# Expert results of a token group are added five routed units after its last unit instead of three

## The diff under test

ADDED moves by two units: 28, 29, 30, 31, 32, 36, 40 for groups 0 to 6. The table of SyncE's loads is keyed by ADDED + 2 before and by ADDED now, so the loads stay beside the same units (28, 29, 30, 31 in layer 0, and 32 and 36 too in layer 1). All else that is keyed by ADDED moves with the additions: SyncE's stores of finished groups in layer 1 (ADDED + 6), and GpSimd's `early_root` (ADDED + 1) and VectorE's `shift` (ADDED + 2) in layer 0.

```diff
     ADDED = {}
     for g in range(NG):
-        ADDED[g] = max(ADDED.get(g - 1, 0) + 1, done_units(g) + 3)
+        ADDED[g] = max(ADDED.get(g - 1, 0) + 1, done_units(g) + 5)
     IN_LOOP = (range(2), range(NG // 2 + 1))
@@ SyncE, loads of results @@
-                early = {ADDED[g] + 2: g for g in range(max(IN_LOOP[layer]) + 3) if ADDED[g] + 2 < UNITS}
+                early = {ADDED[g]: g for g in range(max(IN_LOOP[layer]) + 3) if ADDED[g] < UNITS}
```

## The computation

```python
def _L0_ffn_ref(x, gate_w, gate_b, w1, b1, w2, b2, ws1, bs1, ws2, bs2):
    xf = x.reshape(-1, DIM)
    logits = xf @ gate_w + gate_b
    top_w, top_i = jax.lax.top_k(logits, K)
    gw = jax.nn.softmax(top_w, axis=-1).astype(xf.dtype)
    combine = (gw[:, :, None] * jax.nn.one_hot(top_i, E, dtype=xf.dtype)).sum(axis=1)
    out = jnp.zeros_like(xf)
    for e in range(E):
        h = jax.nn.gelu(xf @ w1[e] + b1[e], approximate=False)
        out = out + combine[:, e:e + 1] * (h @ w2[e] + b2[e])
    shared = jax.nn.gelu(xf @ ws1 + bs1, approximate=False) @ ws2 + bs2
    return (out + shared).reshape(orig_shape)

x = x + _L0_attn_a_ref(_layernorm(x), ...)
x = x + _L0_ffn_ref(_layernorm(x), ...)      # layer 0
x = x + _L0_attn_b_ref(_layernorm(x), ...)
x = x + _L0_ffn_ref(_layernorm(x), ...)      # layer 1
```

## The kernel as it stood

| what | before |
|---|---|
| median of 3 runs | 634.68 us (632.59 to 636.75) |
| profiled execution: its own time, its span | 635.94 us, 634.2 us |
| granted TensorE clock, mean | 0.924 |
| VectorE (DVE) busy | 508.8 us, 80% |
| TensorE (PE) busy | 483.8 us, 76% |
| ScalarE (ACT) busy | 454.5 us, 72% |
| GpSimd (POOL) busy | 371.9 us, 59% |
| chain that ended last: issue, DVE, SyncE's queue, POOL, PE | 25%, 19%, 18%, 17%, 11% |
| VectorE idle until a load of `expert_results`, whole span | 15.6 us, 3 times |

### Its profile

The page is one execution under the profiler, slowest core; times in us unless marked ns, Lnnn a source line. Parts: engine busy times, 40 slices in busy tenths (PEclk is TensorE's granted clock), DMA queues, the critical chain, the costliest instruction groups (busy, mean ns, idle before and its releaser), DMA issues.

```text
span 634.2 us, 13564 instructions
## 1 busy us (share of the span) xinstructions
PE 483.8 (76%) x3827; PEld 358.1 (56%) x3827; DVE 508.8 (80%) x1181; ACT 454.5 (72%) x826; POOL 371.9 (59%) x391
## 2 busy tenths in 40 slices
PE   6788217774891988999677688875998879998770
PEld 6333017762440467888566577753444669997650
DVE  5899898888884448999788699876986479997992
ACT  2688995967592758999667577847797678997650
POOL 7000093337877778777667321147787777777673
PEclk9999858996796899999989999978999999999896
DMA  8810000004334644545741115101445435547943
GB/s 267 243 39 1 1 0 1 1 22 134 94 95 114 122 106 95 98 107 103 179 97 49 61 65 135 34 26 34 135 117 122 107 89 107 103 102 140 229 133 126
DMA packets 116798, 60.76 MB, mean 96 GB/s; under 512 B 81332, under 2 KB 105912, under 8 KB 116728
## 3 DMA queue, kind: packets, MB, share of 16 engines
q1 hardware_dynamic: 107640, 41.14, 28.6%
q0 software_dynamic: 9088, 18.76, 10.5%
HBM read 16.29 MB, written 23.90 MB: 63 GB/s over the span
## 4 chain that ended last, share of the span: by engine, by line
issue 25%; DVE 19%; SPq 18%; POOL 17%; PE 11%; ACT 6%; DMA 3%; POOLq 0%; DVEq 0%; ACTq 0%
POOL routed_rows L808 12%; SPq L630 11%; SPq L639 4%; SPq L628 2%; PE PA L1254 2%; DVE big L2160 2%; DMA side<-expert_results 2%; DVE side L2174 2%; ACT SC L1012 1%; PE PC L1472 1%; DVE BN L1492 1%; POOL RS L733 1%; DVE X L1697 1%; ACT big L1012 1%; DVE W L1620 1%
## 5 line engine op out<-in xcount | busy, mean ns | idle before, releaser
L857 POOL DMA_INDIRECT expert_results<-side,DG x156 | 163.1, 1046 | 58.6 <-issue 46.4
L808 POOL DMA_INDIRECT routed_rows<-big,SLQ x128 | 142.8, 1116 | 51.7 <-issue 39.4
L1472 PE MATMUL PC<-W,big 128*128 x624 | 119.0, 277 | 30.2 <-DVE side L2174 29.4
L1149 ACT ACTIVATE SC<-PA,B1T,scl 128x256 f32<-128x256 f32 x208 | 100.6, 573 | 16.4 <-PE PA L1456 12.1
L2163 DVE SCALAR_TENSOR_TENSOR big<-SC,scl,big 128x1024 f16<-128x1024 f32 x78 | 100.2, 1284 | 2.8
L1474 PE MATMUL PC<-W,big 128*128 x468 | 87.6, 222 | 0.0
L1472 PEld LDWEIGHTS PC<-W,big 128*128 128x128 f16 x624 | 58.5, 99 | 43.4 <-issue 35.6
L2160 DVE TENSOR_SCALAR big<-SC,scl 128x1024 f16<-128x1024 f32 x78 | 66.8, 856 | 5.9 <-ACT SC L1149 5.9
L1159 ACT ACTIVATE big<-PC,DG 128x128 f32<-128x128 f32 x156 | 49.8, 382 | 25.7 <-PE PC L1472 13.1
L733 POOL TENSOR_TENSOR RS<-VA,halfneg 128x4 f32<-128x4 f32 x24 | 25.3, 1055 | 64.5 <-DVE VA L1731 64.4
L2001 DVE SCALAR_TENSOR_TENSOR big<-SC,scl,big 128x1024 f16<-128x1024 f32 x32 | 41.0, 1282 | 25.2 <-ACT big L1119 24.8
(11 more groups left out here) (289 smaller groups left out, 1179.9 us busy)
## 6 DMA issues: line engine op xcount, KB each, us to landing
big<-PB SPq DMA_DIRECT2D x32, 256.0 KB, 3.3
side<-expert_results SPq DMA_DIRECT2D x16, 512.0 KB, 4.1
routed_rows<-pad_zeros SPq DMA_DIRECT2D x23, 128.0 KB
expert_results<-side,DG POOLq DMA_INDIRECT x156
X<-n_L_attn_a_hidden_states SPq DMA_DIRECT2D x2, 1024.0 KB, 7.0
W<-in_L_ffn_w SPq DMA_DIRECT2D x1, 2048.0 KB, 8.5
routed_rows<-big,SLQ POOLq DMA_INDIRECT x128, 2.6
out_x<-X SPq DMA_DIRECT2D x8, 256.0 KB
```

Of the source, the lines that this page charges most:

```text
L808: pool.indirect_dma_start(routed, bass.IndirectOffsetOnAxis(ap=SLQ[:, slot, t, c:c + 1], axis=0), XHL[:, slot, t, c, :].bitcast(I32), None ...
L857: pool.indirect_dma_start(results, bass.IndirectOffsetOnAxis(ap=DG[:, k, r, 0:1], axis=0), YT[:, k, r, :], None).then_inc(result_stored[k] ...
L1149: ins = act.activation(HF[:, k % 3, b * RU:(b + 1) * RU], up_out(k, b), ACT.Gelu, scale=INV1, bias=B1T[:, bass.ds(b1_at + b, 1)])
L1472: last = pe.matmul(both, hh, W2[:, :, at], start=(b == 0), stop=(b == HB - 1))
```

## A guess before measuring

The prediction took VectorE to pace both loops, with every engine nearly full. From 634.7 us it took 7.9 us for the two load waits and added 1.0 us of cost: 627.8 us, range 625.0 to 632.5.

## Measured

New time over old: 0.9894, so faster.

The kernel after takes 627.45 us (median of 4, 626.52 to 629.02) against 634.01 us of the kernel before on the same chip (median of 4): ratio 0.9894, 95% interval 0.9853 to 0.9934. Timed again later it took 626.40 us beside 633.29 us (ratio 0.9887, interval 0.9849 to 0.9924).

What follows compares the result with a forecast made beforehand.

Steps and rivals of the forecast that it cites:

- All of the wait reaches the end: Both layers' loops: VectorE is the pacer from the first addition to the last units, so nearly all of 7.9 us counts.
- Two layers, 7.9 us: VectorE's waits for the first load of expert results, 4.1 us in layer 1 and 3.8 us in layer 0, both go.
- 1.0 us given back: About 0.5 us lost per layer: SyncE's steps with loads exceed 2.64 us, and group 2's load waits for group 0's addition.
- The way to a loss that it named: SyncE, held behind additions, issues rows and tails late and TensorE starves; each layer gives back 4 us and more, 636 us.

## Looking back

### Why the prediction was right

The forecast was 627.8 us (634.7 - 7.9 + 1.0) and the kernel took 627.45 us, 6.6 us less than the 634.01 us of before.

**Main cause.** In each layer's loop VectorE stood idle before the first addition until the load of the results had landed: 3.79 us in layer 0 and 4.13 us in layer 1. With the additions two units later VectorE computes two more units, 5.3 us, while the load flies, and both waits are gone in the profiled execution (a second trace of this kernel has 0.23 us left in layer 1). The stretch from the result of unit 26, the last ahead of the first addition before the change, to that of unit 38, the last, got shorter by 3.84 and 4.12 us. With the loads moved two units as well, the kernel took 633.44 us against 633.19 us of before, and waits of 4.91 and 5.15 us were back. So the distance between load and addition is the cause, not the place of the additions.

**All of the wait reaches the end.** The prediction took VectorE to be the pacer from there on. That held: the differences over the stretch equal the waits within 0.05 us, and in nine traces with waits from 0 to 5.15 us the stretch less the waits stays at 37.3 to 37.5 us in layer 0 and 35.6 to 35.8 us in layer 1. The change in layer 0 alone gave 3.3 us and in layer 1 alone 3.7 us by the ratios (2.6 and 3.3 us by the medians), which add up to the whole within their intervals.

**Two layers, 7.9 us.** The size taken for layer 0, 3.8 us from a load that took 4.05 us from issue to landing, was 3.79 us in VectorE's rows, and 4.13 us for layer 1 was read there. Both are right for the profiled execution of before, which at 635.94 us was 1.9 us above the median. With the additions three units behind, two other traces have less: 3.12 us in an unchanged layer 0, and 3.28 us and then 0.37 us in an unchanged layer 1, 6.8 us in all. That is near the 6.6 us by which the medians differ, and the 6.9 us when they were timed again. One trace each isn't enough to call it shown, but it is the likely reason why the medians gained less than the profiled pair.

**1.0 us given back.** The prediction took off 0.5 us per layer, because SyncE's steps with a load in them (2.86 us) are longer than VectorE's 2.64 us, and because the load of group 2 has to wait for group 0 to be added. No such cost was found. VectorE kept 2.64 us from unit to unit through the steps with the loads, and the load of group 2 went out 6.4 us ahead of its addition, which didn't wait. By the profiled pair the two loops gave 7.96 us, all of the waits. That the sum hit 627.8 us is thus partly luck: two waits read from one execution in which they were long, less a cost that wasn't there.

**The way to a loss that it named.** It said that SyncE, held behind the additions at the loads of later groups, might issue the rows of later units and their tails (gates and destinations) late. After the change SyncE is held a little (1.5 us at the load of group 2 in layer 1, 580.72 to 582.27), and neither the units' results nor the additions of groups 2 to 4 wait for it. Two units further, additions seven behind with the loads where they were, the kernel took 641.77 us: SyncE issued nothing for 6.4 us, and VectorE was idle for 3.6 to 3.9 us at each of three units of layer 1. With six it took 626.59 us. So the mechanism is real, and its cost shows in the time between one and two units beyond the change. With the loads of group 2 and later moved along, seven behind took 625.97 us, so the held queue was the whole of that loss, with what followed from it.

The largest wait left for these loads is one that the change can't touch: 7.55 us before the last group's addition, behind the loop (7.65 us before the change), where its results are stored, loaded and added one after the other.

### What to carry to other kernels

When an engine that paces a loop waits for a load, count in loop steps how far the load is issued ahead of its use, and move the use later if the load can't go earlier. Here the program itself holds the load back: it goes out without a wait of its own, because the tail of the unit beside it already waits until the results of six units earlier are stored, and for group 0 unit 28 is the first at which that suffices. An earlier load with its own wait was not tried. The wait that the rows show is what can be won, but it should be read from more than one trace: first waits of 3.12 to 5.15 us stood in six places with the same distance in units. One step more took most of it (627.93 us), two all or nearly all. Then look at what the load's own queue waits for: with two buffers the next load waits for the addition that has been put off, and everything behind it in that queue is held. Here the gain was flat for a while (four, five and six steps within 1.5 us) and then turned into a loss in a single step (seven steps took 641.77 us, 14 us above five). If a later place is needed, move the loads that depend on the freed buffer along with it.

### What the runs showed of the hardware

A load of 512 KB from device memory landed after 4.05 us and one of 128 KB, the same rows a quarter as wide, after 2.13 us (one row of each, from two kernels). As an estimate from these two rows, that is 384 KB in 1.92 us, some 205 GB/s beside the kernel's other traffic, and about 1.5 us that would be left at no size (2.13 - 131,072 bytes / 205 GB/s). It is a rough one: behind the loop a load of 512 KB landed after 3.61 us, which would make it 266 GB/s and 1.6 us. The Trainium skill, page "DMA: Bandwidth & Descriptors", section "Anatomy of one DMA — SWDGE (gpsimd) path", puts a fixed part of about 2.0 us under each transfer of GpSimd's path and says that it doesn't scale with size. These loads go by SyncE's queue, and two sizes can't show the form of the line, so the rows here neither confirm nor contradict it.

When rows came late with seven units behind, TensorE lost clock too. The table by stage (us; busy time and instructions of TensorE, its weight loads, VectorE, ScalarE and GpSimd; granted clock; DMA share; GB/s):

```profile
572.00:584.00 12.00, 12.00 (x131) 10.96 (x130) 11.86 (x20) 11.22 (x28) 9.17 (x9) 1.00 0.70 169
584.00:596.00 12.00, 8.28 (x86) 7.22 (x85) 8.13 (x12) 5.96 (x17) 8.02 (x8) 0.98 0.51 125
596.00:608.00 12.00, 7.90 (x53) 5.73 (x50) 7.69 (x12) 4.41 (x11) 5.31 (x4) 0.73 0.34 77
```

The granted clock is 1.00 while TensorE is busy all the time and 0.73 in the stretch after the one in which it first stood idle, a mean over stretches at 2.4 GHz and at 1.2 GHz. Ahead of the fall TensorE had waited 3.72 us in one piece for rows, until 595.27, and from 596 to 598 the granted clock was 0.50 (1.2 GHz). With six units behind it was 1.00 in all three stretches, though TensorE was busy for only 6.79 us of the third. How much of the 14 us is clock and how much waiting for rows and tails was not separated.
